# Wide heads: another order of the work within a turn, and the gate broadcast one turn later

### What does this kernel compute?

```python
q = _rope(jnp.einsum('bsd,hdp->bhsp', x, Wq))
k = _rope(jnp.einsum('bsd,hdp->bhsp', x, Wk))
gv = _gate(x, Wsel_v)
v = jnp.einsum('bsd,bhse,hedp->bhsp', x, gv, Wv)
att = jax.nn.softmax(jnp.einsum('bhsp,bhtp->bhst', q, k) / np.sqrt(P), axis=-1)
o = jnp.einsum('bhst,bhtp->bhsp', att, v)
go = _gate(x, Wsel_o)
return jnp.einsum('bhsp,bhse,hepd->bsd', o, go, Wo)
```

### What does the change do?

Within a turn the list was: `col`, `col`, `row`, `row`, `bcast`, `values`, `sums`, `qk`, `onto`, (`max_t`), `v`, `round`, `recip`. Now it is: `bcast`, `row`, `col`, `col`, `row`, (`max_t`), `qk`, `v`, `round`, `onto`, `values`, `sums`, `recip`. `BCAST` goes from 9 to 10, so that `bcast` and `onto` of a half come one turn later, and the loop has one more turn. The ring, its three slots and all the operations are the same.

```diff
-    SUMS, BCAST = 5, 9
+    SUMS, BCAST = 5, 10
...
-            out.extend(("col", b, j, i // 8, i % 8) for i in (2 * d, 2 * d + 1))
-            next(rows, None)
-            next(rows, None)
         if due(self.BCAST):
             h, e = part(self.BCAST)
             out.append(("bcast", *self.of_half(h), e))
+        if m < 64:
+            next(rows, None)
+            out.extend(("col", b, j, i // 8, i % 8) for i in (2 * d, 2 * d + 1))
+            next(rows, None)
+            next(ahead, None)
+        out.extend(self.due)
+        self.due.clear()
+        if d == 0:
+            self.qk(m // 8 + 2, 0)
+        next(vs, None)
+        if m < 2 or 4 <= m < 6:
+            next(vs, None)
+        if d in (2, 4) and m // 8 + 2 < 8:
+            out.append(("round", 0, m // 8 + 2, d // 2 - 1))
+        if d == 2 and m // 8 + 2 < 8:
+            self.qk(m // 8 + 2, 1)
+        if due(self.BCAST + 1):
+            ho, eo = part(self.BCAST + 1)
+            out.append(("onto", *self.of_half(ho), eo))
+            if eo == 3:
+                out.append(("collect", *self.of_half(ho)))
         if 0 < m <= 64:
             k, d0 = (m - 1) // 8, (m - 1) % 8
             for i in (2 * d0, 2 * d0 + 1):
...
         h, x = part(self.SUMS)
-        if due(self.SUMS) and x == 0:
-            out.append(("sums", *self.of_half(h)))
-        if d == 0:
-            self.qk(m // 8 + 2, 0)
-        if due(self.BCAST + 1):
-            ho, eo = part(self.BCAST + 1)
-            out.append(("onto", *self.of_half(ho), eo))
-            if eo == 3:
-                out.append(("collect", *self.of_half(ho)))
-        if m < 64:
-            next(ahead, None)
-        out.extend(self.due)
-        self.due.clear()
-        next(vs, None)
-        if m < 2 or 4 <= m < 6:
-            next(vs, None)
-        if d in (2, 4) and m // 8 + 2 < 8:
-            out.append(("round", 0, m // 8 + 2, d // 2 - 1))
-        if d == 2 and m // 8 + 2 < 8:
-            self.qk(m // 8 + 2, 1)
         if due(self.SUMS):
+            if x == 0:
+                out.append(("sums", *self.of_half(h)))
             out.append(("recip", *self.of_half(h), x))
```

More of the change, by code:

```diff
@@ L967, in turn @@
         due = lambda late: 0 <= (m - late) // 4 < 16
[L968 to L972, removed]
-            out.extend(("col", b, j, i // 8, i % 8) for i in (2 * d, 2 * d + 1))
-            next(rows, None)
-            next(rows, None)
+        if d == 0 and m // 8 + 1 < 8:
+            out.append(("gates_of", *self.pair(m // 8 + 1)))
+        if d == 3 and 8 < m < 64:
+            out.append(("out_weights", b, j))
         if due(self.BCAST):
```

### What did one profiled run look like?

How to read it: one execution, slowest core, us unless ns; L and a number is a source line. 1 busy time by engine, 2 the same in 40 slices (tenths; PEclk the granted TensorE clock), 3 DMA queues, 4 the chain that set the end, 5 groups by cost and what they waited for, 6 DMA issues and landing times.

```text
span 1558.8 us, 16775 instructions; the slowest of 8 cores (1547.5 to 1558.8 us)
## 1 busy us (share of the span) xinstructions
PE 1270.6 (82%) x5146; PEld 516.8 (33%) x5146; DVE 1054.5 (68%) x1445; ACT 642.7 (41%) x1031; POOL 585.3 (38%) x347
## 2 busy tenths in 40 slices
PE   3789898555878999999999999994389994599699
PEld 1233333122323333333333333333134433122257
DVE  1799999768877767677676788774397722685112
ACT  5586775221333323232322233414135674167523
POOL 1577777511576556464646445630300000000000
PEclk9899999866899999999999999997699997689879
DMA  3566666400002101010101100100650001300000
GB/s 91 121 159 160 159 156 168 112 26 26 21 11 61 29 23 29 23 29 23 29 23 26 56 19 1 49 11 0 152 153 6 2 2 42 83 1 1 1 0 8
DMA packets 47796, 81.60 MB, mean 52 GB/s; under 512 B 10208, under 2 KB 17000, under 8 KB 47176
## 3 DMA queue, kind: packets, MB, share of 16 engines
q1 hardware_dynamic: 47712, 80.54, 20.2%
HBM read 68.47 MB, written 8.13 MB: 49 GB/s over the span
## 4 chain that ended last, share of the span: by engine, by line
PE 50%; DVE 16%; issue 12%; ACT 9%; POOL 5%; DMA 4%; SPq 2%; DVEq 0%; POOLq 0%; ACTq 0%
PE ps L1354 6%; PE ps L1327 6%; PE ps L1309 6%; PE ps L2303 5%; PE ps L1288 4%; PE ps L2275 4%; PE ps L2256 3%; ACT shared L1479 3%; DVE n_MX L2437 3%; DVE ps L704 3%; PE ps L2616 2%; POOL s_PA L1884 2%; PE ps L2625 2%; DVE s_MX L1651 2%; PE ps L481 1%
## 5 line engine op out<-in xcount | busy, mean ns | idle before, releaser
L1884 POOL TENSOR_TENSOR s_PA<-s_PA,shared 128x1024 f32<-128x1024 f32 x96 | 229.0, 2385 | 79.2 <-ACT shared L1479 71.9
L1479 ACT ACTIVATE shared<-ps 128x1024 f32<-128x1024 f32 x128 | 130.9, 1025 | 273.4 <-PE ps L1313 270.6
L2437 DVE TENSOR_REDUCE n_MX<-ps 128x1 f32<-128x512 f32 (+1 forms) x320 | 173.0, 600 | 68.8 <-PE ps L2256 49.8
L762 POOL TENSOR_TENSOR m_PR<-m_HH,m_CS 128x512 f32<-128x512 f32 x128 | 161.8, 1276 | 48.8 <-issue 15.0
L2372 ACT ACTIVATE n_P<-ps 128x512 f32<-128x512 f32 (+2 forms) x320 | 148.3, 536 | 67.6 <-PE ps L2278 43.9
L1651 DVE TENSOR_REDUCE s_MX<-ps 128x2 f32<-128x1024 f32 x128 | 147.3, 1195 | 5.0 <-PE ps L1297 5.0
L1309 PE MATMUL ps<-s_QK 64*128 64x512 f32 x512 | 141.7, 630 | 8.1 <-DVE XTB L1643 4.4
L533 PE MATMUL ps<-m_PR,ident 128*128 128x512 f32 x256 | 136.4, 620 | 9.5 <-POOL m_PR L762 9.0
L1643 DVE TENSOR_TENSOR XTB<-ps,s_GVJ 128x1024 f32<-128x1024 f32 x64 | 78.2, 1223 | 91.4 <-PE ps L1288 88.4
L1354 PE MATMUL ps<-s_OG,s_WO 128*128 128x512 f32 x256 | 127.4, 620 | 0.7 <-DVE s_OUTT L1695 0.5
L1327 PE MATMUL ps<-shared,s_V 128*64 128x512 f32 x512 | 126.1, 614 | 0.0
(11 more groups left out here) (356 smaller groups left out, 1995.7 us busy)
## 6 DMA issues: line engine op xcount, KB each, us to landing
m_CS<-m_rows_c SPq DMA_DIRECT2D x128, 256.0 KB, 3.7
m_BS<-m_rows_c SPq DMA_DIRECT2D x20, 256.0 KB, 5.9
s_WV<-in_s_v SPq DMA_DIRECT2D x8, 512.0 KB, 3.7
s_WO<-in_s_o SPq DMA_DIRECT2D x8, 512.0 KB, 4.4
g_w<-in_g_w SPq DMA_DIRECT2D x2, 2048.0 KB
s_TA<-XTB SPq DMA_DIRECT2D x56, 64.0 KB, 2.3
shared<-n_parts SPq DMA_DIRECT2D x5, 384.0 KB
n_KS<-n_parts SPq DMA_DIRECT2D x5, 384.0 KB
```

What stands on the lines that cost most here:

```text
L762: g.tensor_tensor(self.PR[n % 4][:, :], self.HH[n % self.NHH][:, :], self.CS[n % self.NCS][:, :], ALU.mult).then_inc(self.prod_done, 1)
L1479: s.activation(self.P[g % 4], ps, ACT.Exp).then_inc(*r.take(step))
L1884: g.tensor_tensor(PA, PA, P, ALU.add).then_inc(self.add_done, 1)
L2437: v.tensor_reduce(self.MX[:, q, hh, hp, t:t + 1], r.ap((*step, hh))[:, 0:width], AX.X, ALU.max).then_inc(*r.take((*step, hh)))
```

### What were the times without the change?

| what | before |
|---|---|
| time, median of 3 runs | 1592.24 us (1575.8 to 1597.73) |
| profiled execution, its own time | 1560.45 us |
| its span on the slowest core | 1558.8 us |
| TensorE busy, 600 to 900 us of the span, per 100 us | 94.34, 94.35, 94.34 us |
| VectorE busy, the same stretches | 72.11, 73.54, 72.33 us |
| ScalarE busy, the same | 29.59, 29.83, 28.63 us |
| GpSimd busy, the same | 58.03, 55.70, 51.05 us |
| granted TensorE clock, the same | 1.00 |

### What was predicted before the run?

TensorE, busy 94% of each stretch, was taken to bound the wide heads. Minus 27 plus 17 plus 2 gave some 8 us gained, about 12 with part of the gaps before 540 us: 1580 us, range 1552 to 1604.

### What happened to the run time?

Change in run time: +2.6%.

The changed kernel took 1631.18 us (median of 4 runs, 1613.84 to 1698.6), the kernel before beside it 1584.02 us (4 runs, 1569.22 to 1597.73). The ratio is 1.026 with a 95% interval of 1.0132 to 1.0388: slower, by about 41 us. The profiled execution took 1613.84 us (before: 1560.45).

The account below looks back on a forecast made before the run.

Parts of the forecast that it names:

- VectorE late in every turn: Slower case, wide heads: two slots hang on VectorE; 1.2 us delay in each of 64 turns costs 77 us, about 1640 us.
- The gap to be closed: TensorE's idle time ahead of the broadcast, 0.58 us a turn, 27.2 us over 57 broadcasts, closes: minus 27 us.
- No cost for another order of matmul kinds: On TensorE, as many changes between row-tiled, full and column-tiled matmuls remain as before, so nothing was counted for them.
- Two ring slots freed by VectorE just in time: Second column tile and second row tile get their slots just in time, after VectorE work of 1.21 and 1.19 us.
- Sums and reciprocal: Once in four turns, sums' copy and reciprocal precede the broadcast's product on VectorE, delaying the second column tile about 1.1 us.
- Sixteen times this is 17 us given back: The delay of about 1.1 us by sums and reciprocal on VectorE, counted sixteen times: plus 17 us.
- The turns of the first pair: Part of the gaps before 540 us closes as well, taking the gain from some 8 us to about 12 us.
- One more turn at the end, 1 to 2 us: The extra turn at the end moves work but adds little, 1 to 2 us.

### Why was the prediction wrong?

The forecast was 1580 us, about 12 us under the 1592 us known then. The kernel became slower by about 41 us (ratio 1.026, 1.0132 to 1.0388), and the way in which the prediction said that it could end slower, VectorE late in every turn, is not what happened either.

- **Main cause.** The new list puts TensorE's steps directly behind work of VectorE that is not finished, at places that come a few times in eight turns and not in every one. Three such stops, taken out together (a third buffer for projected values, the sums ahead of the value projection, the transpose of the maxima behind the projections), shortened turns 10 to 41 from 340.9 to 306.6 us, below the 323.4 us of the kernel before, and the profiled execution from 1613.84 to 1557.04 us, some 5 us of which arose before the first row tile of the wide heads, where the edits change nothing.
- **The gap to be closed: right.** The prediction took away the idle time ahead of the broadcasts, 0.58 us in a plain turn. The idle time there went from 27.2 to 0.0 us, and the plain turn from 9.44 to 8.86 us.
- **No cost for another order of matmul kinds: right.** The plain turn shortened by exactly the gap, and with the three stops gone TensorE was busy 98.5 to 98.8% of the time between 600 and 900 us.
- **Two ring slots freed by VectorE just in time: right.** The prediction had VectorE free the slots of the second column tile and the second row tile as they are wanted. In a plain turn neither tile waited.
- **Sums and reciprocal: right in size.** 1.1 us once in four turns was forecast. Turns behind sums took 9.98 us for 8.86, and with the sums moved ahead this 1.12 us was gone, while the turns with the sums themselves grew by 0.14 and 0.29 us.
- **"Sixteen times this is 17 us given back" as the only new wait: the step that failed.** Beside the ring slots and the sums, the prediction put every wait of the new order at nothing, and named none of them. Left out were
  - the buffer of projected values: the first product of a pair waits for values that the new order puts behind it. It cost 3.04 us a pair (12.76 us against 9.72 with a third buffer), in six pairs;
  - the maxima: the transpose stands right behind the last row tile, without the reduction and minimum done. It cost 1.87 us a pair (11.70 against 9.83);
  - the table steps, work of VectorE for the next layer: turns 51 to 55 took 61.4 us with them, 45.8 without them, so that they cost some 15 us in the new order; in the old one the five turns took 46.9 us with them, and with the three stops gone they still took 57.3;
  - the granted clock. It was 1.00 between 600 and 900 us before. Behind the new stops it fell to 0.52 for a while on some cores (2.08 us for a column tile's records instead of 1.13). Beyond the shortest time of each turn, turns 10 to 41 held 3 to 14 us, by core, in the changed kernel (on cores 4 to 7 a part of it in spells at 0.81 that no stop explains; cores 0 to 3 had none and held 3.0 to 9.7), and under 0.3 us with the three stops gone. The Trainium skill, "TensorE: Matmul & The Clock Gate", section "A second HAM failure mode: psum-queue depth-cycling", tells of a kernel that idles briefly between groups of matmuls and loses throughput as the clock falls and recovers; the rows here agree.
- **The turns of the first pair.** That part of the gaps before 540 us would close as well was wrong in sign: from the first row tile of the wide heads to turn 10 the kernel took 181.8 us for 175.8, and with the three stops gone still 181.9. There the row tiles waited for VectorE's reductions of the maxima, 14.3 us on core 1 between 400 and 511 us, where they had waited 8.1 us, mostly for value products, and the granted clock was 0.83 to 0.91 by core for 0.91 to 0.97. No run took either of them away.
- **One more turn at the end, 1 to 2 us: right.** The tail, from turn 64 to the last broadcast, grew by 2.1 us. With the later broadcast alone on the old order it grew by 1.7 us, and the kernel took 0.999 of the time before (0.9946 to 1.0034).

In a pair the account is: eight gaps of 0.58 us gained, 4.6 us; two delays by sums, 2.2 us, the values' buffer, 3.0 us, and the maxima, 1.9 us, lost, 7.1 us. That is 2.5 us lost, as the shortest turns have it (83.28 against 80.79 us), and the clock, the turns with table steps and the first pair come on top.

### What carries over to other kernels?

When steps of an in-order list are moved, go through every wait of the moved steps and ask for each whether its producer now stands behind or directly ahead of it, the waits for a free buffer and the rare steps too. Add up a whole period (here eight turns and the turns with extra work), not the plain turn, since the plain turn did just what was forecast. VectorE, busy 72 to 74 us in a hundred before the change, held up TensorE wherever its work came in a clump.

### What did the runs show of the hardware?

A stop of about 1.8 us can be enough to lower TensorE's clock, and is not each time. Between 600 and 900 us the changed kernel had 19 falls to the lower level on its eight cores, and each began within 0.9 us of the matmul behind a stop of 1.84 to 2.10 us. In the second turn of each pair stops of 1.03 and 1.85 us stood close together. Such a turn took 12.76 us on some cores and 14.1 to 15.7 us on others in the same execution; 22 of 40 (8 cores, turns 17, 25, 33, 41 and 49) took over 13.5 us. In the sixth turn of each pair a single stop of 1.84 us (2.1 us in one of them) made 13.4 to 13.7 us out of 11.7 to 12.0 in 13 of 40 cases, and in 32 of 40 when a third value buffer had taken the other stop away. With both stops gone and the sums moved, TensorE stayed at a granted clock of 1.00 from 600 to 900 us on all eight cores, busy 98.6 to 98.7% of it. What decides between the cases was not tried.
